# Attention values projected in token rows and moved into their block form by transfers of 16-column runs

**Profile.** The page is one execution under the profiler, slowest core; times in us unless marked ns, Lnnn a source line. Parts: engine busy times, 40 slices in busy tenths (PEclk is TensorE's granted clock), DMA queues, the critical chain, the costliest instruction groups (busy, mean ns, idle before and its releaser), DMA issues.

```text
span 656.5 us, 20618 instructions
## 1 busy us (share of the span) xinstructions
PE 599.3 (91%) x7960; PEld 534.1 (81%) x7961; DVE 411.5 (63%) x883; ACT 246.5 (38%) x668; POOL 265.2 (40%) x461
## 2 busy tenths in 40 slices
PE   8879899999999999998899777999998759999994
PEld 6768789898888988888777766799998539999994
DVE  4545767878768777765852583888887262443431
ACT  2333544536464454643433401455545202112110
POOL 3121644627254372734552001332441016766762
PEclk9959999999999999998999987999999759999998
DMA  7400011011110101000000054255554101112110
GB/s 253 157 23 21 23 31 43 11 40 30 30 40 10 40 15 36 10 10 2 13 0 22 4 186 136 59 168 154 159 172 118 31 10 45 47 56 60 52 45 12
DMA packets 22074, 38.97 MB, mean 59 GB/s; under 512 B 3542, under 2 KB 15998, under 8 KB 21902
## 3 DMA queue, kind: packets, MB, share of 16 engines
q1 hardware_dynamic: 18574, 29.40, 15.3%
q0 software_dynamic: 3024, 5.32, 2.8%
q10 hardware_dynamic: 432, 3.63, 1.5%
HBM read 27.57 MB, written 11.64 MB: 60 GB/s over the span
## 4 chain that ended last, share of the span: by engine, by line
PE 60%; DVE 13%; issue 8%; POOL 5%; DVEq 3%; ACT 2%; DMA 1%; SPq 0%; POOLq 0%; ACTq 0%
PE ps L428 7%; PE ps L412 7%; PE ps L508 7%; PE ps L909 6%; PE ps L458 5%; PE ps L923 4%; PE ps L437 4%; PE ps L492 3%; PE ps L480 2%; DVEq L1458 2%; PE ps L621 2%; DVE col L1002 2%; DVE big L1277 2%; PE ps L782 2%; PE ps L518 2%
## 5 line engine op out<-in xcount | busy, mean ns | idle before, releaser
L1787 POOL TENSOR_SCALAR col<-col 108x2 f32<-108x2 f32 x44 | 10.8, 246 | 153.1 <-DVE col L971 151.0
L909 PE MATMUL ps<-kT_all,big 96*128 96x128 f32 x504 | 60.6, 276 | 2.1 <-DVE big L1441 1.8
L909 PEld LDWEIGHTS ps<-kT_all,big 96*128 96x128 f32 x504 | 57.9, 191 | 4.4 <-DVE big L1441 3.8
L508 PE MATMUL ps<-kblk,qz 64*108 64x144 f32 x792 | 57.5, 299 | 1.4 <-DVE sc_a L1294 1.4
L1767 ACT ACTIVATE big<-ps 128x384 f32<-128x384 f32 x42 | 20.6, 490 | 100.1 <-PE ps L909 100.1
L508 PEld LDWEIGHTS ps<-kblk,qz 64*108 64x108 f32 x792 | 52.4, 179 | 4.7 <-DVE sc_a L1294 1.6
L492 PE MATMUL ps<-wc,xnT_a 96*36 96x96 f32 (+1 forms) x1056 | 52.7, 252 | 0.0
L458 PE MATMUL ps<-tokc,xg 128*108 128x192 f32 x264 | 49.2, 331 | 0.5 <-DVE xg L1031 0.5
L492 PEld LDWEIGHTS ps<-wc,xnT_a 96*36 96x36 f32 (+1 forms) x1056 | 46.8, 115 | 2.1 <-issue 0.2
L1518 ACT ACTIVATE pTa<-ps 100x432 f32<-100x432 f32 x66 | 30.3, 529 | 37.4 <-PE ps L518 37.2
L923 PE MATMUL ps<-big 128*128 x252 | 44.3, 326 | 0.0
(11 more groups left out here) (225 smaller groups left out, 1381.9 us busy)
## 6 DMA issues: line engine op xcount, KB each, us to landing
x_sb<-x_in SPq DMA_DIRECT2D x22, 324.0 KB, 2.9
big<-moe_in SPq DMA_DIRECT2D x8, 672.0 KB, 5.5
wc<-w_in ACTq DMA_DIRECT2D x1, 2833.5 KB, 9.7
rel_scratch<-big SPq DMA_DIRECT2D x6, 445.5 KB
xg<-rel_scratch SPq DMA_DIRECT2D x11, 243.0 KB
rel_scratch<-xnT_c SPq DMA_DIRECT2D x11, 162.0 KB, 2.0
xnT_a<-rel_scratch SPq DMA_DIRECT2D x11, 162.0 KB, 2.2
h_rows<-hres SPq DMA_DIRECT2D x11, 162.0 KB
```

The costliest lines, as they stand in the source:

```text
L508: last = nc.tensor.matmul(dst, q[rows, i0:i0 + TT], k[rows, :, j0:j0 + NTOK], start=(b == 0), stop=(b == GI - 1))
L909: last = nc.tensor.matmul(bank(u, m // 3)[:, m % 3 * TM:(m % 3 + 1) * TM], w1_now[0:HC + c, u, c, m * 128:(m + 1) * 128], mxT[0:HC + c, u, ...
```

**Starting point.**

- median of three runs: 656.61 us
- the profiled execution's own time: 658.32 us
- its span: 656.5 us, granted TensorE clock 0.955 of full speed
- TensorE matmuls busy: 599.3 us (91%)
- VectorE, ScalarE, GpSimd busy: 411.5, 246.5, 265.2 us
- first loop: one step in about 28.2 us
- second loop: one step in about 9.5 us, from about 410 to 505 us
- `front_v` matmuls, all 22 calls: 1056 records, 52.7 us busy
- `copy_v` activations: 44, 28.2 us busy

**Reference program.**

```python
# block 1
qkv = (x @ w_qkv + b_qkv).reshape(b, n, 3, h, d)
q, k, v = qkv[:, :, 0], qkv[:, :, 1], qkv[:, :, 2]
attn = jnp.einsum('bihd,bjhd->bhij', q, k) * scale[None, :, None, None]
...
attn = jax.nn.softmax(attn, axis=-1)
out = jnp.einsum('bhij,bjhd->bihd', attn, v).reshape(b, n, c)
return out @ w_proj + b_proj
...
# block 3
v = shape_heads(x @ Wv + bv)
...
scores = scores / math.sqrt(D * 3.0)
attn = jax.nn.softmax(scores, axis=-1)
out = jnp.einsum('bhij,bhjd->bhid', attn, v)
```

**Change tried.**

`front_v` projects all 108 token rows of a tile at once: four matmuls a step, with the 108 tokens as the stationary side and all 192 value columns moving, into one PSUM bank, with the even heads' columns ahead of the odd heads'. `copy_v` becomes one activation of 108x384 into `v_rows`, plain token rows. Twelve transfers on SyncE's queue (`move_v`, for each image, each half of the heads and each tile) then write `vblk` from `v_rows` in runs of 16 floats, 64 bytes. TensorE's `values` waits for all twelve (`v_moved`). In the second loop `copy_v` moves ahead of the exponentials on ScalarE, `load_terms` now comes ahead of `load_norm` also for the first two steps, and in the first loop the two pixel loads of a step stand on either side of `move_v`. The semaphore `vblk_ready` is replaced by `v_copied` and `v_moved`. `move_first` is `move_v` without the empty instruction after the wait.

```diff
@@ -89,7 +89,7 @@
             stats0 stats1 stats2 stats4 mean0 mean1 mean2 mean4
             rstd_in0 rstd_in1 rstd_in2 rstd_in4 rstd0 rstd1 rstd2 rstd4
             xn0 xn1 xn2 xn4 xnT_ps0 xnT_ps1 xnT_ps2 xnT_ps4 xnT0 xnT1 xnT2 xnT4
-            h0 h1 h2 h3 q_ps k_ps v_ps vblk_ready qz_ready kblk_ready s_ps biased biased2
+            h0 h1 h2 h3 q_ps k_ps v_ps v_copied v_moved qz_ready kblk_ready s_ps biased biased2
             row_max centred exped row_sum pn_ready pt_ps pT_ready o_ps oT_ready y_ps
             f_qk_ps f_g1_ps f_v_ps f_copied f_v_copied f_g1_ready f_conv_step f_conv_ready f_q0_ready
             f_q_ps f_l_ps f_logits f_s_ps f_biased f_centred f_exped f_sum f_factor f_pn f_pt_ps
@@ -199,6 +199,9 @@
         f_v = in_big(TT, 2, C)
         f_g1T = in_big(GH + 1, 2, TT)
         f_oT = in_big(128, 2, 2, TT)
+        spare = x_sb.rearrange("p u x -> p (u x)")
+        v_rows = [in_big(TT, 2, C), spare[0:TT, 0:2 * C].rearrange("p (u c) -> p u c", u=2)]
+
 
         rel_low = big[0:BP, 0:REL_LOW].rearrange("p (i r x) -> p i r x", i=NTOK, r=4)
         rel_high = big[0:97, REL_LOW:REL_COLS].rearrange("p (i q x) -> p i q x", i=NTOK, q=2)
@@ -273,7 +276,7 @@
         norm_out = {0: xn_a, 1: xn_b, 2: xn_b, 4: xn_b}
         norm_outT = {0: xnT_a, 1: xnT_b, 2: xnT_c, 4: xnT_b}
         norm_bank = {0: 2, 1: 7, 2: 6, 4: 6}
-        V0, V1 = (2, 3), (2, 3)
+        V0, V1 = 2, 2
         TURN0, TURN1, TURN_LAST = (6, 7, 2), (0, 1, 6), (6, 5, 2)
         rel_flat = rel2.rearrange("t p x -> (t p x)")
         low_terms_at = rel_flat[0:NT * TT * 8 * NTOK].rearrange("(m x) -> m x", x=8 * NTOK)
@@ -316,14 +319,34 @@
             sp.dma_start(scale_cols[96:128, 0, :], w_in[0:32, at_scale:at_scale + 2])\
                 .then_inc(sem["side_tables"], 16)
 
-            def load_pixels(i):
-                for u in range(2):
-                    before = (i - 1) * 2 + u
-                    sp.wait_ge(sem["xg_ready"], before + 1)
-                    plain(sp)
-                    sp.wait_ge(sem["ssq_ready"], GI * (before + 1))
-                    plain(sp)
-                    sp.dma_start(x_sb[:, u, :], x_in[i * 2 + u]).then_inc(load_x[u], 16)
+            def load_pixels(i, u):
+                before = (i - 1) * 2 + u
+                sp.wait_ge(sem["xg_ready"], before + 1)
+                plain(sp)
+                sp.wait_ge(sem["ssq_ready"], GI * (before + 1))
+                plain(sp)
+                sp.dma_start(x_sb[:, u, :], x_in[i * 2 + u]).then_inc(load_x[u], 16)
+
+            def move_v(at, s):
+
+                sp.wait_ge(sem["v_copied"], at + 1)
+                plain(sp)
+                for b in range(GI):
+                    for h in range(2):
+                        for u in range(2):
+                            sp.dma_start(vblk[64 * h:64 * h + NTOK, u, b * 6:(b + 1) * 6, 16 * h:16 * h + 16],
+                                         v_rows[s][b * NTOK:(b + 1) * NTOK, u, h * HC:(h + 1) * HC]
+                                         .rearrange("p (k d) -> p k d", d=D)).then_inc(sem["v_moved"], 16)
+
...
 
             def save_norm(i):
 
@@ -331,12 +354,23 @@
                 plain(sp)
                 sp.dma_start(saved[i], xnT_c[0:HC].rearrange("p u c t -> p (u c t)")).then_inc(sem["xnT_saved"], 16)
 
-            for i in range(1, 4):
-                load_pixels(i)
+            load_pixels(1, 0)
+            load_pixels(1, 1)
+            load_pixels(2, 0)
+            move_first(0, 0)
+            load_pixels(2, 1)
+            load_pixels(3, 0)
+            move_v(1, 0)
+            load_pixels(3, 1)
             with sp.Fori(4, NP) as i:
-                load_pixels(i)
+                load_pixels(i, 0)
+                move_v(i - 2, 0)
+                load_pixels(i, 1)
                 save_norm(i - 4)
-            for i in range(NP - 4, NP):
+            move_v(NP - 2, 0)
+            save_norm(NP - 4)
+            move_v(NP - 1, 0)
+            for i in range(NP - 3, NP):
                 save_norm(i)
 
             half = BP // 2
@@ -388,16 +422,18 @@
                 sp.dma_start(xn_rows.rearrange("(t p) c -> p t c", p=TT)[:, tiles_of(i), :], xn_b[:])\
                     .then_inc(sem["xn_stored"], 16)
 
-            load_norm(1)
-            load_terms(1)
-            load_norm(2)
-            load_terms(2)
+            for i in range(1, 3):
+                load_terms(i)
+                load_norm(i)
+                move_v(NP + i - 1, 1)
             with sp.Fori(3, NP) as i:
                 load_terms(i)
                 load_norm(i)
+                move_v(i + NP - 1, 1)
                 store_rows(i - 3)
                 part = bass.ds((i - 3) * MOE_PART, MOE_PART)
                 sp.dma_start(big[:, part], moe_in[:, part]).then_inc(sem["moe_weights"], 16)
+            move_v(2 * NP - 1, 1)
             store_rows(NP - 3)
             store_rows(NP - 2)
             store_rows(NP - 1)
@@ -481,18 +517,16 @@
                                                    norm_out[k][:, u, c * HC:(c + 1) * HC], ident[0:TT, 0:TT])
                 last.then_inc(xnT_ps[k], 1)
 
-            def front_v(weights, banks, sides=(0, 1)):
+            def front_v(weights, n, sides=(0, 1)):
 
                 for u in sides:
-                    for b in range(GI):
-                        for c in range(2):
-                            rows = HC + c
-                            for h in range(2):
-                                heads = weights[0:rows, c, :].rearrange("p (k h d) -> p k h d", k=6, h=2)[:, :, h, :]
-                                last = nc.tensor.matmul(bk(banks[u])[64 * h:64 * h + NTOK, b * 96:(b + 1) * 96],
-                                                        xnT_a[0:rows, u, c, b * NTOK:(b + 1) * NTOK], heads,
-                                                        start=(c == 0), stop=(c == 1))
-                last.then_inc(sem["v_ps"], 1) if u else None
+                    for c in range(2):
+                        rows = HC + c
+                        last = nc.tensor.matmul(bk(n)[0:TT, u * C:(u + 1) * C].rearrange("p (h k d) -> p h k d", h=2, k=6),
+                                                xnT_a[0:rows, u, c, :],
+                                                weights[0:rows, c, :].rearrange("p (k h d) -> p h k d", k=6, h=2),
+                                                start=(c == 0), stop=(c == 1))
+                last.then_inc(sem["v_ps"], 1) if 1 in sides else None
 
             def scores(at):
 
@@ -632,7 +666,7 @@
                         pe.wait_ge(sem["rms2_in"], a + 1)
                     ffn_scores(c)
                 if b is not None:
-                    pe.wait_ge(sem["vblk_ready"], b + 1)
+                    pe.wait_ge(sem["v_moved"], (b + 1) * 192)
                     values(b, 3)
                 if a is not None:
                     transpose_norm(0, a)
@@ -680,7 +714,7 @@
                     embed(n, 1)
                 if b is not None:
                     if a is not None:
-                        pe.wait_ge(sem["vblk_ready"], a + 1)
+                        pe.wait_ge(sem["v_copied"], a + 1)
                     ffn_project(b)
                 if c is not None and n is not None:
                     transpose_norm(2, c)
@@ -833,12 +867,14 @@
                     if c is not None:
                         pe.wait_ge(xnT_s[4], c)
                         pe.wait_ge(sem["choice_step"], c)
-                    pe.wait_ge(sem["vblk_ready"], NP + b + 1)
                     turn(NP + b, TURN1)
                 if a is not None:
                     pe.wait_ge(sem["load_xnT"], a * 16 + 16)
+                    if b is not None:
+                        pe.wait_ge(sem["v_copied"], NP + b + 1)
                     front_v(slab("v1"), V1, (0,))
                 if b is not None:
+                    pe.wait_ge(sem["v_moved"], (b + NP + 1) * 192)
                     pe.wait_ge(sem["pT_ready"], 3 * (NP + b) + 3)
                     values(NP + b, 0)
                 if a is not None:
@@ -1492,15 +1528,11 @@
                 A.activation(norm_outT[k][0:HC], bk(norm_bank[k] if n is None else n)[0:HC, 0:4 * TT]
                              .rearrange("p (u c t) -> p u c t", u=2, c=2), ACT.Copy).then_inc(xnT_s[k], 1)
 
-            def copy_v(at, banks):
+            def copy_v(at, n, s):
 
                 act.wait_ge(sem["v_ps"], at + 1)
-                for h in range(2):
-                    rows = slice(64 * h, 64 * h + NTOK)
-                    last = A.activation(vblk[rows, :, :, 16 * h:16 * h + 16],
-                                        ps[rows, banks[0]:banks[1] + 1, 0:GI * 96]
-                                        .rearrange("p u (g d) -> p u g d", d=D), ACT.Copy)
-                last.then_inc(sem["vblk_ready"], 1)
+                A.activation(v_rows[s], bk(n)[0:TT, 0:2 * C].rearrange("p (u c) -> p u c", u=2), ACT.Copy)\
+                    .then_inc(sem["v_copied"], 1)
 
             def diagonal(q):
 
```

(23 more changed lines are left out.)

**After the run.** Change in run time: +8.2%.

The changed kernel takes 709.6 us (median of four runs, 706.5 to 714.3) against 656.6 us: a ratio of 1.0817, with a 95% interval of 1.0747 to 1.0887. It is 53 us slower, where +24 us was forecast.

A forecast was written before the change was run, and what follows sets the result against it. TensorE was taken to set both loops' steps before the change, a circle of about 13 us the second loop's after it. +35 us there, less 8 in the first loop and 3 for cheaper packets, gave +24: 680 us, range 645 to 715.

The forecast's parts named there:

- TensorE bounds both loops: Both loops: TensorE sets the step, so the smaller projection saves 0.8 us per first-loop step and 0.95 in the second.
- The 8 us of the forecast: First loop: the gain of about 8 us from the shorter value projection, expected to stay.
- Enough room for the moves in the first loop: First loop: the twelve transfers have 20 us before the values matmuls, which should be enough.
- The circle of the second loop: Second loop: copy 0.7, first issue 0.4, packets 8, landing 2, values 1.0, projection 0.8; about 13 us against 9.48.
- The line through the packet prices: DMA queues: a line through 87 ns at 1.58 KB and 365 ns at 8.4 KB gives 25 ns at 64 bytes.
- The way to a faster kernel that the forecast named: Second loop: packets near 25 ns hide behind their issues, the loop closes in 9.2 us, 645 us; faster had chance 0.22.

**Why the forecast had the direction and missed the size.**

**The main cause.** The kernel went from 656.6 to 709.6 us because SyncE's queue has to issue twelve transfers in each step of the second loop, one after the other, and each holds the queue for 0.78 us. Twelve take 10.05 us, which is more than the whole step took before (9.5 us). The loop takes 14.7 us a step on the mean. With that loop put back alone, the kernel took 648.8 us; with only the issues split over two queues, and the same packets moved, it took 665.4 us.

The chain of waits of the changed kernel shows it. These are pieces in order of time (start, length, what):

```profile
443.44 0.87 SPq L337
...
456.18 0.33 SPq L406
...
457.33 0.34 SPq L397
...
457.76 0.85 SPq L337
...
458.66 0.79 SPq L337
...
459.49 0.78 SPq L337
...
466.21 0.78 SPq L337
...
467.03 1.98 DMA vblk<-x_sb
...
469.28 1.66 PE ps L566 x72
470.94 1.56 PE ps L525 x4
...
472.71 0.34 SPq L397
...
473.15 0.85 SPq L337
```

Read it from 457.76 on as a circle: issue twelve times (457.76 to 467.8), the last one lands (to 469.0), the values matmuls, the second half of the projection, one row load, and the next twelve issues. It closes in 15.4 us. In the step before it, from 443.44 to 457.76 us, the chain never leaves SyncE's queue: the twelve moves, the six other transfers of a step and the small instructions between them fill 14.3 us. So the queue alone comes to about 14.3 us a step, and where its moves have to wait for TensorE a step is longer. The Trainium skill, "Perfetto Trace Analysis", section "What "DMA-bound" means", names an issuing engine's track that is solid with DMA slices as one of the things that a kernel can be bound on; by that rule this loop is issue-bound, and the trace agrees: the twelve issues follow each other with gaps of 0.04 to 0.15 us.

**TensorE bounds both loops: right before the change, not after it.** The step was read correctly as TensorE's (47.11 of 47.42 us busy in the second loop). In the first loop it was so by a hair. The forecast took 0.8 us off each step. The eight records of the projection took 1.61 us there, where the 48 had taken 2.25 and the forecast, by the output projection, had 1.47; and of the 0.64 us saved only 0.18 reached the step, which went from 28.24 to 28.06 us, since the chain then runs through GpSimd's gate of the expert attention and VectorE:

```profile
143.95 1.20 POOL col L1829
...
145.40 0.92 POOL gs L1841 x2
...
149.73 0.48 POOL gs L1869 x2
...
155.14 0.72 POOL gs L1900
...
156.59 0.88 DVE pr L1163
157.51 0.77 PE ps L629 x6
158.28 1.30 PE ps L494 x8
```

With half of the remaining projection left out of the kernel, a step still lasted 28.03 us. The 8 us of the forecast are nearly there all the same (7 us with only the first loop changed), but not for the reason given: the steady steps give some 1.5 us. The rest lies in the ramp, where the projection of the second step, run partly at the lower clock before, went from 3.12 to 1.54 us, and in the stretch between the loops. How much of it is the change is open, as the ramp step from the first scores to the second lasted between 22.3 and 28.8 us in the traces of the kernels that keep the changed first loop, against 27.9 before.

**Enough room for the moves in the first loop: right.** They have 20 us there, they take 10.3 us to issue, and no wait of the first loop's chain is a move.

**The circle of the second loop: right in form, wrong in its largest term.** The forecast added copy, first issue, packets, landing, values and projection, took 8 us for the packets at 50 ns each, and let the issues (twelve at 0.34 us, 4.1 us) hide behind them. It was the other way round. The packets cost 10 ns each, about 1.6 us a step on sixteen engines, and the issues cost 0.84 us each with their gaps, 10.05 us in all. Two errors of opposite sign met: 12.9 us was forecast for the circle, 15.4 was measured. That the direction came out, and that 709.6 lies inside the forecast's 645 to 715 us, is in part luck: the term that was to make the step long, the packets, did not, and with cheap packets the forecast itself came to 645 us. It also put the queue's other transfers at nothing, about 4.2 us of the 14.3 in a full step. The failed step is the price of an issue. It was read from a transfer between HBM and the core's memory (0.34 us) and used for one that stays inside the core's memory. With 384-byte rows in place of 64-byte runs an issue still took 0.71 us and the kernel 700.1 us; with the same shapes read from HBM a median issue took 0.40 us and the kernel 669.9 us.

In sums: the forecast had +35 us for the second loop, -8 for the first and -3 for cheaper packets, +24. By the traces it was +50.1 in the second loop, +7.5 behind it and -9.4 ahead of it, +48.2 between the profiled executions (+53 between the medians).

On the queue as a resource the Trainium skill says, in "DMA: Bandwidth & Descriptors", section "Issuing engines are not separate DMA queues", that issuing on several engines saves only the time on the sequencer, "which is usually small relative to the DMA itself". The first half agrees with the run on two queues. The second half does not hold in this kernel: that time was 10.05 us of a 15.4 us step, against 2.0 us from the last issue to its landing, and splitting it gave back 44 us.

**The line through the packet prices: wrong.** A line through the means of two queues (87 ns at 1.58 KB, 365 ns at 8.4 KB) gave 25 ns at 64 bytes and was called a lower bound. The measured price is 592 us over 60,192 added packets, 10 ns. A line drawn from two large sizes says little about one 25 times smaller.

**Nothing said on the end of the loop and the clock.** Behind the last step the changed kernel loses 7.5 us, as its last twelve issues run with nothing beside them (546.2 to 556.5 us). And with TensorE idle in every step its granted clock fell to 0.72 in the loop. That looks like a cause, with the scores matmuls on the chain at 4.59 us in some steps in place of 2.41 before:

```profile
492.40 4.59 PE ps L542 x36
```

It is mostly a follower: with the wait filled by unused matmuls and the clock at 0.93, the kernel took 707.3 us and the loop 143.5 us, 3.3 less. One step of that loop still ran at the low clock, and the added matmuls cost something themselves, so the clock's own share is not known to the microsecond.

**The way to a faster kernel that the forecast named** (cheap packets hide behind their issues, the loop closes in 9.2 us, 645 us) had its condition met on the packets, at 10 ns each, and failed on the issues.

**What to carry to other kernels.**

Before a copy on an engine is replaced by transfers, count the transfers in a step and multiply by what one holds the issuing queue, read from a transfer with the same two ends; add what the queue issues already. If the sum comes near the step, the queue is the new limit, however few bytes move. With the transfers kept, a second issuing queue gave back 44 us here, and runs six times as long 9.5 us. Fewer, larger transfers should help too, but no run tried them. And where TensorE has only a few tenths of a microsecond over the next chain (0.18 us a step here), the gain from shortening it ends there: look in the trace for the second longest circle first.

**What the runs showed of the hardware.**

- One transfer within the core's own memory, 36 partitions of 384 bytes in runs of 64, held the issuing queue for 0.78 us (0.80 with the other source tile), on SyncE's and on ScalarE's queue alike. The same transfer read from HBM held it for 0.40 us at the median, and stores of 162 KB and of 111 KB from the core's memory to HBM for 0.36 us.
- Cutting the same bytes into six times as many runs added 0.064 us to an issue (0.714 to 0.778 us). The 60,192 packets that the moves added to the queue, nearly all of 64 bytes, took about 10 ns of engine time each.
- The last of twelve such moves had landed 2.0 to 2.8 us after its issue began.
